# Layer 1's norms split between the experts and project stages, in a new order

### Which function is being tuned?

```python
h = _layernorm(x) * (1 + cb) + sb              # layer 0, second half
x = x + gb * _L0_ffn_ref(h, ...)               # 64 routed experts (top 8) and 2 shared ones
h = _layernorm(x) * (1 + ca) + sa              # layer 1, first norm, with the batch's rows ca, sa
# inside _L1_attn_ref(h, ...):
res = h
xn = _layernorm(h) * g1 + b1                   # second norm
q, k, v, qv = _lin(xn, Wq, bq), _lin(xn, Wk, bk), _lin(xn, Wv, bv), _lin(xn, Wqv, bqv)
# later: res + _lin(out, Wf, bf)
```

### What does the change do?

The layer 1 norms of chunks 0 to 6 move into the experts stage: while chunk c is computed, VectorE makes the statistics, the first norm and the modulation of chunk c-1 from its finished rows, two token tiles at a time, and the statistics of the result; the modulated rows h are stored by DMA with two numbers a row (the second norm's factor and offset) in a new array. The preparation of the next chunk goes to later slices, the ring of spread buffers goes from 4 to 3, and weight_t from two buffers to one. GpSimd computes two more powers a chunk.

The project stage loads h and the two numbers, and ScalarE applies the second norm to them. The last chunk's half batch (h7) is still normed there, by VectorE, during the first batch. The stage is unrolled over the batches, has 8 PSUM banks, 4 temporaries and two buffers each of rows, x_t, parts and values, and turns the next batch's rows between the query/key products and the value products. GpSimd keeps two powers and the weight loading.

```diff
-    RING, PAIR, LOW_AT = 4, 2, 29
+    RING, PAIR, LOW_AT = 3, 2, 33
...
+                    def store_h(c, half):
+                        sp.wait_ge(h_ready, at(c, 2, half + 1))
+                        sp.dma_start(dst_h[c, :, half * HALF:(half + 1) * HALF], h[:]).then_inc(h_stored, 16)
+
+                    def store_stat(c):
+                        sp.wait_ge(stat_ready, at(c, 1, 1))
+                        sp.dma_start(dst_stat[c], moments_h).then_inc(stat_stored, 16)
 
                     def main(c, slot, back, prepare):
                         if back:
                             store(c - 1)
-                        if prepare:
+                            sp.dma_start(mod_rows[:], mod_d[1, (c - 1) // PER_BATCH, 0:2 * DIM].rearrange("(w n) -> w n", n=DIM)
+                                         .partition_broadcast(P)).then_inc(mod_rows_in, 16)
+                        else:
                             load_next(c + 1)
                         for q in range(RING, PAIRS):
                             sp.wait_ge(scaled_ready, at(c, HIDDEN, q - RING + 1))
                             spread_weights(slot, q)
+                            if back and q == 7:
+                                store_h(c - 1, 0)
+                            if back and q == 11:
+                                sp.wait_ge(x_free, at(c - 1, 1, 1))
+                                if prepare:
+                                    load_next(c + 1)
+                                else:
+                                    sp.dma_start(x[:], src[c]).then_inc(res_in, 16)
+                            if back and q == 12:
+                                store_h(c - 1, 1)
+                            if back and q == 15:
+                                store_stat(c - 1)
...
+                    def main(c, slot, back, prepare):
+                        if back:
+                            for n, (of, to) in enumerate(((var, rstd), (var_h, rstd_h))):
+                                pool.wait_ge(ln_var, at(c - 1, 2, n + 1))
+                                pool.tensor_tensor(to, of, power, ALU.pow).then_inc(ln_rstd, 1)
...
-                                {10: turn, 14: route, 28: turn_weights}.get(q, lambda *_: None)(c + 1, 1 - slot)
+                                {18: turn, 21: route, 32: turn_weights}.get(q, lambda *_: None)(c + 1, 1 - slot)
...
-                        return {5: statistics, 7: normalise, 10: low_halves, 15: shift, 18: probabilities, 20: choose,
+                        return {13: statistics, 15: normalise, 18: low_halves, 22: shift, 24: probabilities, 25: choose,
                                 LOW_AT: weights_low}
...
+                    def norm_pieces(c):
+
+                        def statistics(half):
+                            vec.wait_ge(x_ready, at(c, KT, KT))
+                            for t in range(half * HALF, (half + 1) * HALF):
+                                vec.bn_stats(stats[:, t], x[:, t]).then_inc(vec_step, step.one())
+
+                        def variance():
+                            statistics(1)
+                            step.wait()
+                            for t in range(CT):
+                                vec.bn_aggr(moments[:, t], stats[:, t]).then_inc(vec_step, step.one())
+                            step.wait()
+                            vec.tensor_scalar(var, moments[:, :, 1], EPS, None, ALU.add).then_inc(ln_var, 1)
+
+                        def normalise(half):
+                            vec.wait_ge(h_stored, at(c, 32, 16 * half))
+                            for n in range(HALF):
+                                t = half * HALF + n
+                                ins = vec.tensor_scalar(h[:, n], x[:, t], moments[:, t, 0:1], rstd[:, t:t + 1],
+                                                        ALU.subtract, ALU.mult)
+                                if half == 0 or n < HALF - 1:
+                                    ins.then_inc(vec_step, step.one())
+                                else:
+                                    ins.then_inc(x_free, 1)
+
+                        def first_half():
+                            vec.wait_ge(ln_rstd, at(c, 2, 1))
+                            newton_rsqrt(vec, step, rstd, var, scratch)
+                            step.wait()
+                            normalise(0)
+
+                        def second_half():
+                            vec.wait_ge(x_stored, at(c, 16, 16))
+                            normalise(1)
+
+                        def modulate(half):
+                            step.wait()
+                            if half:
+                                vec.wait_ge(x_free, at(c, 1, 1))
+                            vec.wait_ge(mod_rows_in, at(c, 16, 16))
+                            vec.tensor_tensor(h[:], h[:], mod_rows[:, SCALE_A].unsqueeze(1).to_broadcast([P, HALF, DIM]),
+                                              ALU.mult).then_inc(vec_step, step.one())
+                            step.wait()
+                            vec.tensor_tensor(h[:], h[:], mod_rows[:, SHIFT_A].unsqueeze(1).to_broadcast([P, HALF, DIM]),
+                                              ALU.add).then_inc(h_ready, 1)
+
+                        def statistics_h(half):
+                            vec.wait_ge(h_ready, at(c, 2, half + 1))
+                            for n in range(HALF):
+                                vec.bn_stats(stats[:, half * HALF + n], h[:, n]).then_inc(vec_step, step.one())
+
+                        def variance_h():
+                            statistics_h(1)
+                            step.wait()
+                            for t in range(CT):
+                                vec.bn_aggr(moments_h[:, t], stats[:, t]).then_inc(vec_step, step.one())
+                            step.wait()
+                            vec.tensor_scalar(var_h, moments_h[:, :, 1], EPS, None, ALU.add).then_inc(ln_var, 1)
+
+                        def finish():
+                            vec.wait_ge(ln_rstd, at(c, 2, 2))
+                            newton_rsqrt(vec, step, rstd_h, var_h, scratch)
+                            step.wait()
+                            vec.scalar_tensor_tensor(moments_h[:, :, 0], moments_h[:, :, 0], -1.0, rstd_h,
+                                                     ALU.mult, ALU.mult).then_inc(vec_step, step.one())
+                            step.wait()
+                            vec.tensor_copy(moments_h[:, :, 1], rstd_h).then_inc(stat_ready, 1)
+
+                        return {0: lambda: statistics(0), 1: variance, 3: first_half, 4: lambda: modulate(0),
+                                5: lambda: statistics_h(0), 8: second_half, 9: lambda: modulate(1), 10: variance_h,
+                                12: finish}
...
+                def load_h(b):
+                    count = TILES if b < LAST else CT
+                    past(sp, rows_ready, TILES * (b - 1))
+                    sp.dma_start(h[b % 2][:, 0:count], src_h[b, :, 0:count]).then_inc(h_in[b % 2], 16)
+                    sp.dma_start(stat[b % 2][:, 0:count], src_stat[b, :, 0:count]).then_inc(h_in[b % 2], 16)
...
-                def rows_of(index):
-                    pool.wait_ge(h_ready, at(index, TILES, 0))
-                    pool.wait_ge(var_ready, at(index, 2, 1))
+
+                def rsqrt(n):
+                    pool.wait_ge(var_ready, n)
                     pool.tensor_tensor(rstd[:], var[:], power[:], ALU.pow).then_inc(rstd_ready, 1)
-                    pool.tensor_copy(mod_now[:], mod[:, index]).then_inc(mod_copied, 1)
-                    pool.wait_ge(mod_copied, at(index, 1, 1))
-                    for t in range(TILES):
-                        pool.wait_ge(normal_ready, at(index, TILES, t + 1))
-                        pool.tensor_tensor(h[:, t], h[:, t], mod_now[:, SCALE_A], ALU.mult).then_inc(h_scaled, 1)
-                        pool.wait_ge(h_scaled, at(index, TILES, t + 1))
-                        pool.tensor_tensor(h[:, t], h[:, t], mod_now[:, SHIFT_A], ALU.add).then_inc(h_ready, 1)
-                    pool.wait_ge(var_ready, at(index, 2, 2))
-                    pool.tensor_tensor(rstd[:], var[:], power[:], ALU.pow).then_inc(rstd_ready, 1)
-                rows_of(0)
-                trips(pool, lambda trip, last: None if last else rows_of(trip + 1))
+
+                rsqrt(1)
+                rsqrt(2)
 
             @block.tensor
             def _(pe):
...
+                def rows_of_batch(b):
+                    act.wait_ge(h_in[b % 2], 32 * (b // 2 + 1))
+                    for t in range(TILES):
+                        own = b == LAST and t >= CT
+                        if own and t == CT:
+                            act.wait_ge(stat7_ready, 1)
+                        source, col = (h7[:, t - CT], moments[:, t - CT]) if own else (h[b % 2][:, t], stat[b % 2][:, t])
+                        if b >= 2 and t == 0:
```

(136 more changed lines are left out.)

256 lines of the change are left out of this document (106 added, 150 removed).

### What did one profiled run look like?

One profiled execution on the slowest core, in us unless ns is written; L12 is line 12 of the kernel. 1 busy time (PEld: TensorE's weight loads), 2 busy tenths in 40 slices (PEclk: granted clock), 3 DMA queues, 4 the chain that ended last, 5 costly groups with the idle time before them and its releaser, 6 DMA issues. The chain is left out here.

```text
span 3547.9 us, 55251 instructions
## 1 busy us (share of the span) xinstructions
PE 3111.1 (88%) x18240; PEld 2555.4 (72%) x18240; DVE 2299.8 (65%) x4887; ACT 1317.7 (37%) x1835; POOL 885.2 (25%) x879
## 2 busy tenths in 40 slices
PE   3998966999999999935599999999999999976676
PEld 2777755788778777824378888888888888865665
DVE  4776647667666666667666666666666666636776
ACT  1444424233223222213244444444444444434444
POOL 0110110000000000033124444444444444443443
PEclk7999988999999999966699999999999999987888
DMA  3010024223222222224410000000000000010111
GB/s 114 19 36 18 24 70 143 86 78 96 82 86 82 90 84 80 72 99 120 137 35 18 18 18 18 18 18 18 19 19 19 18 18 18 15 30 34 50 50 38
DMA packets 144702, 186.46 MB, mean 53 GB/s; under 512 B 25396, under 2 KB 88500, under 8 KB 144060
## 3 DMA queue, kind: packets, MB, share of 16 engines
q1 hardware_dynamic: 143852, 184.42, 17.3%
q10 hardware_dynamic: 720, 0.40, 0.0%
HBM read 147.64 MB, written 32.90 MB: 51 GB/s over the span
## 5 line engine op out<-in xcount | busy, mean ns | idle before, releaser
L1840 PEld LDWEIGHTS at_out<-at_values,at_prob 128*128 128x128 f32 x8192 | 999.5, 192 | 74.9 <-issue 0.7
L1840 PE MATMUL at_out<-at_values,at_prob 128*128 (+1 forms) x8192 | 1013.9, 276 | 0.0
L1907 DVE TENSOR_REDUCE at_half_max<-at_max 128x1 f32<-128x512 f32 x1024 | 659.3, 686 | 408.3 <-PE at_max L1805 402.5
L1882 ACT ACTIVATE at_prob<-at_score 128x1024 f32<-128x1024 f32 x512 | 524.9, 1025 | 724.2 <-PE at_score L1815 722.4
L1092 ACT ACTIVATE moe_hidden<-moe_hidden,moe_b 128x512 f32<-128x512 f32 x320 | 220.5, 691 | 655.0 <-PE moe_hidden L125 593.6
L1805 PE MATMUL at_max<-at_k_stack,at_q_stack 96*128 96x512 bf16 x1024 | 325.8, 387 | 30.8 <-DMA at_k_stack<-parts_dram 18.7
L1815 PE MATMUL at_score<-at_q_stack,at_k_stack 120*128 120x512 bf16 x1024 | 307.9, 381 | 0.4 <-ACT at_prob L1882 0.4
L1771 POOL TENSOR_TENSOR at_product<-at_mixed,at_weight 128x1024 f32<-128x1024 f32 x64 | 123.0, 1922 | 714.4 <-DVE at_weight L1963 714.4
L123 PE MATMUL moe_hidden<-moe_x_t_hi,moe_w_hi 128*128 128x512 f32 x640 | 257.1, 402 | 25.1 <-PEq L922 19.9
L1208 DVE TENSOR_TENSOR moe_hidden<-moe_hidden,moe_spread 128x512 f32<-128x512 f32 x256 | 176.7, 690 | 151.3 <-ACT moe_hidden L1092 149.0
L125 PE MATMUL moe_hidden<-moe_x_t_hi,moe_w_lo 128*128 128x512 f32 x640 | 255.2, 399 | 0.0
(11 more groups left out here) (361 smaller groups left out, 5192.0 us busy)
## 6 DMA issues: line engine op xcount, KB each, us to landing
moe_spread<-expert_weights_dram SPq DMA_DIRECT2D x512, 128.0 KB, 2.9
parts_dram<-pj_parts SPq DMA_DIRECT2D x16, 768.0 KB, 3.5
at_q_stack<-parts_dram SPq DMA_DIRECT2D x384, 32.0 KB, 1.7
at_k_stack<-parts_dram SPq DMA_DIRECT2D x384, 32.0 KB, 1.7
moe_x<-x_ga_dram SPq DMA_DIRECT2D x16, 512.0 KB, 4.3
moe_load_staging<-in_moe_w_dram SPq DMA_DIRECT2D x16, 512.0 KB, 5.2
ga_x_ln<-in_x_dram SPq DMA_DIRECT2D x4, 1024.0 KB, 5.6
ga_x_res<-in_x_dram SPq DMA_DIRECT2D x4, 1024.0 KB, 5.3
```

What stands on the lines that cost most here:

```text
L1840: mm = pe.matmul(bank[:, place:place + V_USED], prob[head.half][:, j, t * P:(t + 1) * P], values[:, b * TILES + j, 0:V_USED], start=(j == ...
L1882: act.activation(prob[scoring.half][:, t], score_ps[t % 2][:], ACT.Exp).then_inc(prob_ready, 1)
L1907: vec.tensor_reduce(half_max[:, t, half:half + 1], max_ps[half][:], X_AXIS, ALU.max).then_inc(max_read, 1)
```

### What were the times without the change?

| what | value |
|---|---|
| median of 3 runs | 3543.12 us (3542.08 to 4085.91) |
| the profiled execution, its time / its span | 3549.84 us / 3547.9 us |
| mean granted TensorE clock | 0.928 |
| busy share: TensorE, VectorE, ScalarE, GpSimd | 88%, 65%, 37%, 25% |
| instructions | 55251 |
| HBM read, written | 147.64 MB, 32.90 MB |

### What was expected?

The prediction took TensorE to bound the experts stage and a chain waiting for rows to bound project. From 3543 us, 74 off and 10 added gave 3479, then 3477 for better loads, with a range of 3458 to 3502.

### Did it help?

The kernel now needs 2.3% less time.

| what | before | after |
|---|---|---|
| median | 3545.22 us (4 runs) | 3463.68 us (4 runs, 3456.49 to 3465.78) |
| ratio after to before, 95% interval | | 0.9769 (0.9749 to 0.9789) |
| the profiled execution's span | 3547.9 us | 3461.3 us |
| mean granted TensorE clock | 0.928 | 0.939 |
| experts: first to last scaling of y (seven chunks) | 832.6 us | 830.1 us |

The account below looks back on a forecast made before the run.

Parts of the forecast that it names:

- 74 us gained in the project stage: Project stage: taking the norms off its chain cuts it from 214 us to 140, so 74 us gone.
- a gain under 2%: Whole kernel: time within 2% of before, chance 0.57, against 0.40 for faster by over 2%.
- What moves isn't free ... 1 to 2 us a chunk, 10 us in all: Experts stage: the moved norm work costs 1 to 2 us in each of seven chunks, 10 us in all.
- half of VectorE's new work in a chunk's first six slices: Experts stage: half of about 10 us a chunk sits behind the add-back, where TensorE waits for VectorE's scaled slices.
- the ring of 3 spread buffers: Experts stage: the shorter spread ring was named with the moved work's cost of 1 to 2 us a chunk.
- 140 us to its last values: Project stage: 28 + 40 + 2 x 25 + 22 = 140 us, against 214 before.
- The start: Project stage: first split about 28 us after the experts' end, since loads and weights stay there.
- the first batch: Project stage: 40 us, as it carries the fold of the value weights and the last chunk's norm.
- the middle batches: Project stage: 25 us each, bound by VectorE's splits, low halves and value additions, some 20 us, plus hand-over gaps.
- the last one: Project stage: the last batch takes 22 us, with the last stores.
- loads that might come out better: Project stage: its loads may come out a little better, so 3477 us instead of 3479.
- VectorE's three operations on a bank of queries or keys: Project stage: a batch has 8 of VectorE's own splits, of about 1.8 us each.

### Why was the prediction right, and which step of it was wrong?

The forecast was 3477 us, from 3543, as 74 us gained in the project stage less 10 us lost in the experts stage. Measured were 3463.7 us, 82 us faster and inside the range, with the sign and the mechanism of the gain as foretold. The gain is above 2%, though, where the forecast had held a gain under 2% likelier: one of its two terms, the cost of the moved work, is not there.

**The main cause.** Before the change, the project stage made two norms a batch on VectorE, with a modulation on GpSimd between them, in the same loop as its own products; a batch took 49 us. With these norms simply left out of the old loop, and none of the new structure, a batch takes 29 us, the stage falls from 234.5 to 155.8 us and the kernel from 3541 to 3461 us: as fast as the change. The change reaches 152.3 us. And with the norm work put back into the new structure, ScalarE's rows waiting for its end, the stage takes 248.3 us. So the gain is the norm chain's removal, and all of it is kept because the chain's new place is free. TensorE's clock is not behind it: the mean granted clock of the stage rises only from 0.64 to 0.72, and the matmuls that a batch's first split waits for take 0.63 us each in all four batches of the kernel after, and 0.40 to 0.63 us in the kernel before.

**The step that failed: "What moves isn't free ... 1 to 2 us a chunk, 10 us in all".** It costs nothing. Seven chunks of experts take 830.1 us with the norms in them and 830.3 us with the norms left out. The prediction had half of VectorE's new work in a chunk's first six slices, where TensorE waits for its scaled slices, and took the lateness there for a loss. VectorE's new work is as large as foretold (8.5 us a chunk, for about 10), but TensorE loses nothing by it. The trace has VectorE working without a wait for 22.5 us (801.3 to 823.8 us), and TensorE busy all the while. I read this as the lag of two slices between the first and the second product taking up VectorE's lateness, which the later slices, where it has idle time, give back; how late it could be before TensorE waits was not tried. Nor did the ring of 3 spread buffers cost anything that shows: VectorE waited for no spread row in the seven chunks, and the experts stage of before takes 829.1 to 832.6 us in the three kernels that have it as it was.

**The step that was right, and its sizes.** The project stage was put at 140 us to its last values; it takes 133.6 (215.5 before, where the prediction had said 214). The start was 23.2 us and not 28: with the norms left out of the old loop it is 29.0, and the rest comes from the new order, in which TensorE turns the first rows without waiting for the weights and VectorE folds the value weights behind the first batch's splits; the first batch took 37.9 of 40; the middle batches 28.3 and 27.5 and not 25, since ScalarE's rows sit between the splits and VectorE waits 3.2 us for them, and again about 3 us for the first products; the last one 16.7 to its last value, where the 22 of the sum also had the stores. These errors partly cancel, by luck, and leave 6.4 us. With the 10 us of the failed step that is 16 us, about the distance from the sum, 3479, to the measured time; the forecast took off 2 more for loads that might come out better.

**What the prediction didn't name.** Part of what was removed was contention. With GpSimd's modulation cut to one column in the kernel before, and every VectorE operation and wait kept, the kernel takes 3515.7 us for 3542.4, and the stage loses 28.6 us; 22.0 of these are VectorE's own operations, which run at up to twice their length while GpSimd works beside them (the first norm of a batch 5.32 us and not 2.67). The other 50.1 of the 78.7 us that go with the norms I put down to VectorE's own norm work; no run shows that share by itself. The prediction took VectorE's three operations on a bank of queries or keys at about 1.8 us, its length without GpSimd, and so had this in the sum without saying where it came from.

**What the rest of the change is worth.** With 4 PSUM banks for 8, 2 temporaries for 4 and the turn behind the value products the kernel takes 3480 us, 16 us more: I read this as the new structure making up for ScalarE's rows and for the last chunk's norm, which the change keeps in the stage; no run takes these two out alone. The choice of ScalarE for the stored rows' norm is worth nothing that shows: on VectorE it takes 3461.1 us for 3463.7.

### What carries over to other kernels?

Work on a helper engine is moved best into a stage that another engine bounds. Then leave the moved work out of that stage and time it, since a helper without idle time is not yet a loss: here VectorE had no gap for 22.5 us, and TensorE was busy all the while. Before a stage is restructured, leave the suspected work out of the old one and time it; here that gave 78.7 of the 82.2 us. When work leaves GpSimd, count also what VectorE's operations beside it gain.

### What did the runs show of the hardware?

GpSimd's elementwise work slows VectorE, by kind of operation. Beside GpSimd's two-input operations of 256 columns (0.72 to 1.17 us each), VectorE's norm of a tile (one input in SBUF, fp32; eight of them in a row take 5.32 us for 2.67) takes 0.67 us for 0.33, the cast of 512 columns to bf16 0.83 for 0.43, two-input subtractions of 512 columns 0.87 to 1.21 for 0.69; the statistics of a tile take 0.41 us either way. The Trainium skill, GPSIMD Engine Reference, section Specifications, names the SBUF interfaces as shared with VectorE, with contention for VectorE's instructions in a 2-port mode or with two SBUF inputs; this case's traces agree, and the unaffected statistics are the other side of it. The Trainium skill, VectorE: DVE Perf Modes, section The perf-mode tier table, puts scalar operations and copies of fp32 in SBUF at double rate and two-tensor operations at single rate; by that rule, which the undisturbed lengths here bear out (0.33 us for 256 columns, 0.69 for 512 with two inputs), the operations that lose a factor of two are those that run doubled.
